# Another order at both ends of a conditioned mixture-of-experts kernel and at its change of phase

## What was changed

At the start ScalarE's queue loads all of A at once, SyncE's queue loads all eight of the first group's condition blocks behind two pieces of x and one of B, and A is turned ahead of and between the first conditionings; three routings, two combinations of A and two splits of weights change places in the first round, and the order of the batches within a round (BATCH) has two entries swapped. In the last round the second weights' load is issued ahead of the first p and gates, and the gates are turned after the last block of the last product. In the first pair of the second phase VectorE adds products 1 to 3 ahead of the split of the last weights. The last pair's store is cut in three.

```diff
-        BATCH = [(0, 0), (0, 1), (1, 0), (1, 1), (0, 2), (0, 3), (1, 2), (1, 3)]
+        BATCH = [(0, 0), (0, 1), (1, 0), (0, 2), (1, 1), (0, 3), (1, 2), (1, 3)]
 # SyncE
+            def store_last():
+                q = PAIRS - 1
+                rows = out_rows[q * 2 * P:(q + 1) * 2 * P, :].rearrange("(t p) d -> p t d", p=P)
+                for done, tile, first, end in ((5, 1, BANK, D), (6, 0, 0, D), (7, 1, 0, BANK)):
+                    sp.wait_ge(o_done, PROD * q + done)
+                    sp.dma_start(rows[:, tile, first:end], io[q % IOS][:, tile, first:end]
+                                 ).then_inc(stored[q % IOS], 16)
             load_x(0, 0)
+            load_x(0, 1)
+            load_b(0)
             sp.wait_ge(cond_in, 16)
-            load_cond_weights(sp, 0, 0, range(TILES // 2))
-            load_x(0, 1)
-            for m in range(4):
-                load_a(m)
+            load_cond_weights(sp, 0, 0, range(TILES))
             load_x(0, 2)
-            for m in range(4, MC):
-                load_a(m)
             load_x(0, 3)
-            load_b(0)
...
                 else:
+                    load_down_weights(1)
                     load_p(0)
                     spread_gates(0)
-                    load_down_weights(1)
 # ScalarE
-            act.wait_ge(cond_in, 16)
-            load_cond_weights(act, 0, 0, range(TILES // 2, TILES))
+            for m in range(MC):
+                load_a(m)
             for i in range(2):
                 router_hi(i)
-            batch(0, 0)
-            batch(0, 1)
             for m in range(4):
                 a_evict(m)
+            weights_hi(0, 0)
+            batch(0, 0)
+            for m in (4, 5):
+                a_evict(m)
+            batch(0, 1)
+            for m in (6, 7):
+                a_evict(m)
             batch(0, 2)
-            for m in range(4, MC):
-                a_evict(m)
-            weights_hi(0, 0)
             batch(0, 3)
             b_evict(0, 0)
             b_evict(0, 1)
+            weights_hi(0, 1)
             batch(0, 4)
-            weights_hi(0, 1)
...
-                                if m == 0:
+                                if m == (0 if more else 3):
                                     gates_out(q)
 # VectorE, first pair of the second phase
             operand_lo(0, 4)
-            for q in range(PAIRS):
+            add(0, 0)
+            operand_lo(0, 5)
+            operand_lo(0, 6)
+            for j in range(1, 4):
+                add(0, j)
+            weights_lo(1, 6)
+            gate(1)
+            combine(1, S1)
+            combine(1, S2)
+            operand_lo(1, 0)
+            operand_lo(1, 1)
+            add(0, 4)
...
 # TensorE
             for i in range(2):
                 turn_router(i)
+            for m in range(4):
+                turn_a(m)
             condition(0, 0)
+            for m in (4, 5):
+                turn_a(m)
             condition(0, 1)
-            pe.wait_ge(wr_lod, 2)
-            for m in range(4):
+            for m in (6, 7):
                 turn_a(m)
             route(0, 0)
             condition(0, 2)
             route(0, 1)
-            for m in range(4, MC):
-                turn_a(m)
             condition(0, 3)
-            route(0, 2)
             for half in range(2):
                 turn_b(0, half)
             condition(0, 4)
-            route(0, 3)
...
-                            route(q, 4 + m)
+                            if q > 0:
+                                route(q, 4 + m)
+                            elif m == 0:
+                                route(q, 2)
+                                route(q, 3)
+                            else:
+                                route(q, 3 + m)
                         if j == 0 and m == 3:
+                            if q == 0:
+                                route(q, 6)
                             scores_by_rows(q, 0)
...
-                        if j == 6 and m == 0:
+                        if j == 6 and m == (0 if more else 3):
                             turn_gates(q)
```

More of the change, by code:

```diff
@@ L202, in conditioned_moe_kernel @@
         OUT_OF = [(0, 0), (0, 0), (0, 1), (1, 1), (1, 1), (0, 1), (1, 0)]
-        BATCH = [(0, 0), (0, 1), (1, 0), (1, 1), (0, 2), (0, 3), (1, 2), (1, 3)]
+        BATCH = [(0, 0), (0, 1), (1, 0), (0, 2), (1, 1), (0, 3), (1, 2), (1, 3)]
+        AT = {batch: k for k, batch in enumerate(BATCH)}
         A_MADE = {T1: 1, T2: 2, NT4: 3, T3: 4}
@@ L285, in _ @@
         def _(sp):
-            a_rows = lora_a.rearrange("k r d -> (k r) d")
             def load_x(r, k):
@@ L309, in load_cond @@
                              .rearrange("(o b) -> o b", o=1)).then_inc(cond_next[r % 2], 16)
-            def load_a(m):
-                sp.dma_start(a_stage(m), a_rows[m * P:(m + 1) * P, :]).then_inc(a_landed[m], 16)
             def load_b(n):
@@ L505, in _ @@
                     spread_gates(q + 2)
-                store_out(q)
+                if q + 1 < PAIRS:
+                    store_out(q)
+                else:
+                    store_last()
                 if q + IOS < PAIRS:
@@ L509, in _ @@
             for i in range(IOS):
-                sp.wait_ge(stored[i], 16 * len(range(i, PAIRS, IOS)))
+                sp.wait_ge(stored[i], 16 * (len(range(i, PAIRS, IOS)) + (2 if i == (PAIRS - 1) % IOS else 0)))
         @block.gpsimd
@@ L539, in _, with load_a @@
         def _(act):
+            a_rows = lora_a.rearrange("k r d -> (k r) d")
+            def load_a(m):
+                act.dma_start(a_stage(m), a_rows[m * P:(m + 1) * P, :]).then_inc(a_landed[m], 16)
             def router_hi(i):
@@ L549, in a_evict @@
                 nc.scalar.activation(lo_place([B11, T3][m // HK])[:, :, (m % HK) * P:(m % HK + 1) * P],
-                                     bank_a[:, 2 * m % 4, :].rearrange("p (j q) -> p j q", j=JB),
+                                     bank_a[:, (2 * m + 2) % 4, :].rearrange("p (j q) -> p j q", j=JB),
                                      ACT.Copy).then_inc(a_out[0], 1)
@@ L577, in batch @@
                 if BATCH[k][0] == 0:
-                    if r > 0 and k in (0, 4):
+                    if r > 0 and BATCH[k][1] in (0, 2):
                         act.wait_ge(m_ps, HK * (PROD * r + BATCH[k][1] // 2 - 1))
@@ L583, in batch @@
                 else:
-                    act.wait_ge(y_used, STEPS8 * r + {3: 3, 6: 4, 7: 7}[k])
+                    act.wait_ge(y_used, STEPS8 * r + {4: 3, 6: 5, 7: 7}[k])
                 act.wait_ge(y_kept, n + 1)
@@ L691, in _ @@
                                 batch(q, 5 + m)
-                                if m == 1:
+                                if m == (1 if q > 0 else 2):
                                     scores_out(q, 0)
@@ L738, in a_evict @@
                 nc.vector.tensor_copy(lo_place([B21, B22][m // HK])[:, :, (m % HK) * P:(m % HK + 1) * P],
-                                      bank_a[:, (2 * m + 1) % 4, :].rearrange("p (j q) -> p j q", j=JB)
+                                      bank_a[:, (2 * m + 3) % 4, :].rearrange("p (j q) -> p j q", j=JB)
                                       ).then_inc(a_out[1], 1)
@@ L804, in up_combine @@
                     dve.wait_ge(s_made, 8 * q + S_STEP[j, half] - 1)
-                    dve.wait_ge(y_lod, n + {S3: 3, S2: 1, S4: 5}[j] + half)
+                    dve.wait_ge(y_lod, n + AT[{S3: (1, half), S2: (0, half), S4: (0, 2 + half)}[j]] + 1)
                 nc.vector.tensor_tensor(halves(dst, half), halves(a, half), halves(b, half), how).then_inc(s_made, 1)
@@ L917, in _ @@
                 router_lo(i)
-            batch_lo(0, 0)
-            batch_lo(0, 1)
             for m in range(4):
                 a_evict(m)
-            batch_lo(0, 2)
-            for m in range(4, MC):
+            batch_lo(0, 0)
+            for m in (4, 5):
+                a_evict(m)
+            batch_lo(0, 1)
+            for m in (6, 7):
                 a_evict(m)
@@ L926, in _ @@
             weights_lo(0, 0)
-            batch_lo(0, 3)
+            for k in (2, 3, 4):
+                batch_lo(0, k)
             a_combine(T2)
-            a_combine(NT4)
-            batch_lo(0, 4)
-            weights_lo(0, 1)
             for q in range(UPAIRS):
@@ L936, in _ @@
                     if j == 0:
-                        for k in (5, 6, 7):
-                            batch_lo(q, k)
+                        batch_lo(q, 5)
+                        if q == 0:
+                            a_combine(NT4)
+                        batch_lo(q, 6)
+                        if q == 0:
+                            weights_lo(0, 1)
+                        batch_lo(q, 7)
                         rows_of(q, 0)
@@ L993, in _ @@
             operand_lo(0, 4)
-            for q in range(PAIRS):
+            add(0, 0)
[10 more added lines that the diff above has]
+            add(0, 4)
+            operand_lo(1, 2)
+            combine(1, S3)
+            operand_lo(1, 3)
```

(13 more changed lines are left out.)

## The program it belongs to

```python
# x (128, 64, 1024) f32, itok (128,) of 16 conditions, W (16, 64, 64), A (64, 16, 1024), B (64, 1024, 16), Wr (64, 1024)
y = einsum('bct,bcd->bdt', x, W[itok])             # a 64x64 matrix for each item
xf = y.reshape(-1, 1024)
scores = xf @ Wr.T                                 # 64 experts
top_vals, top_idx = top_k(scores, 16)
G = zeros.at[rows, top_idx].set(softmax(top_vals))
h = einsum('nd,krd->nkr', xf, A)                   # 1024 x 1024 in effect
out = x + 2.0 * einsum('nkr,kdr->nd', h * G[:, :, None], B)
```

## Where the time went without the edit

| | before |
|---|---|
| median of 3 runs | 1444.73 us (1443.18 to 1444.84) |
| profiled execution | 1442.69 us, span 1441.0 us |
| TensorE busy | 1403.1 us, 97% |
| VectorE busy | 896.1 us, 62% |
| ScalarE busy | 495.8 us, 34% |
| granted TensorE clock, mean | 0.991 |

### One profiled run, no edit

How to read it: one execution, slowest core, us unless ns; L and a number is a source line. 1 busy time by engine, 2 the same in 40 slices (tenths; PEclk the granted TensorE clock), 3 DMA queues, 4 the chain that set the end, 5 groups by cost and what they waited for, 6 DMA issues and landing times.

```text
span 1441.0 us, 25015 instructions
## 1 busy us (share of the span) xinstructions
PE 1403.1 (97%) x9960; PEld 1149.0 (80%) x9960; DVE 896.1 (62%) x1468; ACT 495.8 (34%) x705; POOL 75.7 (5%) x134
## 2 busy tenths in 40 slices
PE   6899999999999999999999889999999999999998
PEld 5688888888888878888887768888888888888887
DVE  4694662843825627538357777777777777777773
ACT  5454426335344263353454322222222222222220
POOL 1210201102002011020000000000000000000000
PEclk9999999999999999999999989999999999999999
DMA  7215225133342153341427856666656666666651
GB/s 244 79 44 183 82 102 188 63 109 127 117 157 81 58 173 121 115 137 44 162 96 242 290 176 226 226 219 221 215 209 232 213 225 231 221 227 220 212 203 59
DMA packets 157522, 235.99 MB, mean 164 GB/s; under 512 B 9950, under 2 KB 120414, under 8 KB 155870
## 3 DMA queue, kind: packets, MB, share of 16 engines
q1 hardware_dynamic: 153246, 232.36, 46.6%
q0 software_dynamic: 3840, 1.97, 0.5%
q10 hardware_dynamic: 320, 0.07, 0.0%
HBM read 156.76 MB, written 77.59 MB: 163 GB/s over the span
## 4 chain that ended last, share of the span: by engine, by line
PE 91%; DVE 4%; DMA 1%; issue 1%; ACT 1%; SPq 1%; DVEq 0%; ACTq 0%
PE chain_a L1179 24%; PE bank_a L1142 23%; PE bank_bc L1142 16%; PE chain_c L1179 12%; PE chain_b L1179 6%; PE bank_bc L1080 5%; PE bank_bc L1094 3%; PE bank_bc L1095 2%; DMA w_f<-bt_dram 1%; DVE w L787 1%; DMA w_f<-w_dram 1%; DVE slot L812 1%; PE bank_bc L1056 0%; DVE w_f L767 0%; PE bank_bc L1102 0%
## 5 line engine op out<-in xcount | busy, mean ns | idle before, releaser
L1179 PE MATMUL chain_a<-w,op 128*128 128x512 f32 x1536 | 366.1, 391 | 8.2 <-issue 8.2
L1142 PE MATMUL bank_a<-slot,w 128*128 128x512 f32 x1536 | 367.5, 393 | 0.2
L1179 PEld LDWEIGHTS chain_a<-w,op 128*128 128x128 f32 x1536 | 289.7, 189 | 69.0 <-issue 8.6
L1142 PEld LDWEIGHTS bank_a<-slot,w 128*128 128x128 f32 x1536 | 287.1, 189 | 63.5 <-DVE slot L812 3.2
L1142 PE MATMUL bank_bc<-slot,w 128*128 128x512 f32 x1152 | 274.4, 395 | 7.5 <-DVE rows L757 4.7
L1142 PEld LDWEIGHTS bank_bc<-slot,w 128*128 128x128 f32 x1152 | 217.6, 190 | 54.0 <-DVE rows L757 5.1
L1179 PE MATMUL chain_c<-w,op 128*128 128x512 f32 x768 | 184.5, 389 | 0.0
L1179 PEld LDWEIGHTS chain_c<-w,op 128*128 128x128 f32 x768 | 144.1, 188 | 29.9
L913 DVE TENSOR_TENSOR io<-chain_a,io 128x512 f32<-128x512 f32 x128 | 88.3, 690 | 125.4 <-PE chain_a L1179 123.4
L662 ACT ACTIVATE op<-p 128x512 fp32r<-128x512 f32 x96 | 57.1, 627 | 302.9 <-DVE p L876 238.2
L662 ACT ACTIVATE op<-s 128x512 fp32r<-128x512 f32 x128 | 80.6, 632 | 151.5 <-PE chain_a L1179 74.8
(11 more groups left out here) (78 smaller groups left out, 1078.6 us busy)
## 6 DMA issues: line engine op xcount, KB each, us to landing
x_in<-in_x SPq DMA_DIRECT2D x64, 512.0 KB, 4.1
p<-h_dram SPq DMA_DIRECT2D x32, 1024.0 KB, 7.7
gt<-g_dram SPq DMA_DIRECT2D x256, 128.0 KB
io<-in_x SPq DMA_DIRECT2D x32, 1024.0 KB, 5.2
out<-io SPq DMA_DIRECT2D x32, 1024.0 KB, 3.9
h_dram<-out_t SPq DMA_DIRECT2D x96, 256.0 KB, 2.1
h_dram<-out_u SPq DMA_DIRECT2D x8, 1024.0 KB, 4.9
w_f<-in_L_ffn_A SPq DMA_DIRECT2D x8, 512.0 KB, 8.2
```

The costliest lines, as they stand in the source:

```text
L1142: last = nc.tensor.matmul(up_bank(j, m), w7[j][:, a, c, m * P:(m + 1) * P], o[:, b, c % 2, :], start=(first and c == 0 and i == 0), stop=( ...
L1179: last = nc.tensor.matmul(chain_of(q, j), o[:, a, kt, :], w[:, b, kt, :], start=(first and kt == 0 and i == 0), stop=(kt == HK - 1 and i = ...
```

## Measured

Slower: a run takes 0.56% more time than it did.

The changed kernel takes 1451.64 us (1450.46 to 1453.0, 4 runs) where the kernel before takes 1443.95 us on the same chip: a ratio of 1.0056, 95% interval 1.0038 to 1.0073. It is 7.7 us slower; the forecast was 13.5 us faster.

What follows compares the result with a forecast made beforehand. TensorE is busy for 97% of the span, so only its idle gaps can be had back: some 9 us at the change of phase, 3 at the start, 1.5 at the end; 1444.7 - 13.5, about 1431 us, range 1423 to 1438.

Steps and rivals of the forecast that it cites:

- The rounds: From the first round's end to the last round's second product; the forecast change was 0 us.
- The start: Start of the kernel: first product some 4.5 us earlier, 2.2 us less idle, 3.4 us handed back; gain 3 us.
- The idle of 2.2 us: At the start: TensorE idle to go besides the first product's some 4.5 us earlier start.
- The 3.4 us: At the start: time handed back in moved routes and a wait for the seventh batch's split.
- The change of phase: Between the phases: two gaps close, about 9.4 us; later waits about 1 lower net; gain some 9 us.
- New waits in the second phase: Early second phase: waits of 7 to 10 us against 10.5 before, about 1 lower net.
- The late residual: Second phase: first residual starts some 4 us later behind the gates' store; in the slower case it stalls the third product.
- The end: Last store: 256 KB instead of 1 MB, 2.1 us to landing; gain 1.5 us.
- The case for slower: Third and seventh products stall at half clock, condition weights crawl behind A's 4 MB; 1448 us, chance of slower 0.03.

## Review

### Why the prediction was wrong

The main cause of the loss is a swap of two entries in the order in which a round takes its batches, in force in all eight rounds. It puts the routing (the router's matmuls) of one batch, (0, 2), at the end of each round, where the split of that batch can't be done: its buffer is read by the round's last product until that ends. TensorE then stands 1.31 us in each of seven rounds, 9.2 us in all. With the old order put back from the second round on the changed kernel took 1442.77 us instead of 1451.64 and the seven waits were gone; with the new order alone the kernel before took 1453.79 us instead of 1443.96 and had the same seven waits.

- **The rounds: the failed step.** The prediction looked for effects at the start, at the change of phase and at the end, and put the rounds between them at nothing, without a reason. The order of batches stood in the diff, and the wait for a product's end ahead of that batch's split in the kernel. What was left out was to follow the swapped batch through a later round: product ends, 1.06 us on ScalarE, 1.23 us on VectorE, with 1.1 us of conditioning to fill them, so 1.3 us open, times seven. These durations could be had from the trace before. From the end of the first round to the second product of the last one it was 676.26 us before and 685.96 after.
- **The lists are in order.** The next product block reads batches that were split earlier, and still it started only behind the routing, at 148.28 us in the first of these rounds, and so 1.31 us late. The Trainium skill (PSUM — Partial Sum Buffer, Engine vs sequencer instructions) says that ScalarE's and VectorE's queues are strictly first in, first out, and that matmuls start in program order. The trace agrees.
- **The start: the wrong sign.** Forecast was a gain of 3 us: the condition blocks, which the first conditionings need, were to land near 16 us, the first product block was to start some 4.5 us earlier, 2.2 us of idle were to go besides, and 3.4 us were to be handed back in moved routings and a wait. The first conditioning started at 22.9 us, the first product block 2.0 us later than before (38.48 instead of 36.49), and the first round ended 5.7 us later. The blocks came 12.6 us later than before. Of these, 4.0 us are that their issue began at 9.87 instead of 5.84, some 2.6 that this queue issued eight instead of four, and 5.7 that the first issue alone took 6.28 us instead of about 0.6, behind B and x in the same queue and beside A's 4 MB. The first two terms alone would give about 17 us (an estimate from these times), so the term that was mis-sized is the landing of the blocks, and what it lacked is this first issue. The router's weights came later too (TensorE's first matmul at 10.57 instead of 6.12). The idle of 2.2 us seems counted twice: both waits of that length before, ahead of the matmuls at 10.27 and 35.44 us, lie ahead of the first product block and so within its earlier start. The 3.4 us were about right: behind the first product block the first round took 36.9 us instead of 33.2. With the old order of batches back, and half of the blocks issued ahead of x and B and half ahead of A's loads, the first product block started at 34.70 us, against 38.71 with only the old order back, and the first round ended at 71.66 instead of 75.59.
- **A second queue did not take A's loads out of the way.** A's loads were moved to ScalarE's queue, and the router's weights in SyncE's queue took 7.5 us to land instead of 3.8; with A's loads issued only behind half of the condition blocks (and x and B behind the other half) they took 3.8 again. The Trainium skill (DMA: Bandwidth & Descriptors, Issuing engines are not separate DMA queues) says that transfers issued by different engines run on the same 16 DMA engines, and that a second issuing engine saves only issue time. The trace agrees.
- **The change of phase: right in kind, half in size.** The load of the second weights of the second phase went out first, VectorE caught up, and two waits of TensorE ahead of the last products of the first phase, 2.79 and 2.73 us, went together with the slower matmuls behind them, as forecast. New waits in the second phase were forecast at 7 to 10 us, slower matmuls included, and came to about 15: 5.42 us ahead of the first product, which then took 5.04 us instead of 2.88; 2.58 us ahead of the third, then at 4.57 instead of 2.88; and 3.05 us ahead of the seventh. So 4.2 us were gained and not 9. (The forecast's own terms, 9.4 for the two waits that went and about 1 for the later ones, add up to 10.4, of which it took 9.) The late residual, for which the third waits, and the late last weights had been seen. The wait of the first product for the eviction of the gates had not: with the gates turned last, ScalarE's list has that eviction behind the split of weights whose load landed only at 824.04 us. With the gates turned behind the first block of the last product again (and the old order of batches back) the kernel took 1434.15 us, against 1442.77 with only the old order back, so the late turning gave away 8.6 us.
- **The end: right.** Smaller last stores were forecast to give 1.5 us; from the last addition's start to the end of the span it was 3.2 us instead of 5.1.

The forecast's sum of -13.5 us and the +9.3 us of the two profiles differ by 8.7 at the start, 9.7 in the rounds, 4.8 at the change of phase and -0.4 at the end. The case for slower that the prediction named, at 1448 us and with a chance of 0.03, had the late condition blocks and the third product's stall right, but it too held nothing for the rounds.

### What to carry to other kernels

When a table of order is edited for the sake of one round, walk the swapped entry through a middle round: which buffer it writes, who reads that buffer last, and what stands ahead of its consumer on the engine that must not wait. Multiply what stays open by the number of rounds before looking at the ends. And a step moved later to save a wait (the gates' turning) also moves everything that stands behind it in other engines' lists: look for the first consumer there, and at what each list holds ahead of it.

### What was not expected of the hardware

One issue of a 16 KB load took 6.28 us in SyncE's queue, where the seven behind it took about 0.5 us each; it stood behind x and B, in a stretch in which the DMA engines moved around 400 GB/s. In the two other kernels with this order of loads it took 6.19 and 6.27 us. Before, four such issues took 2.47 us together, and 2.48 with the blocks put ahead of B and the second piece of x. Whether the queue's own loads or A's hold the issue up was not tried.

A stop of TensorE does not cost the same clock each time. In the changed kernel twelve matmuls took 5.04 us after 5.42 us of waiting, and 24 took 5.71 us (full speed) after 3.05. In two windows around the first of these stretches the granted clock was 0.77 and 0.75, in one around the second 1.00:

```profile
822.00:828.00 6.00, 0.57 (x4) 0.37 (x3) 3.38 (x4) 3.96 (x6) 0.00 (x0) 0.77 0.31 119
828.00:836.00 8.00, 7.42 (x24) 5.55 (x23) 0.88 (x2) 0.96 (x2) 0.00 (x0) 0.75 0.78 210
...
850.00:856.00 6.00, 2.95 (x14) 2.14 (x13) 5.93 (x10) 2.93 (x5) 0.00 (x0) 1.00 0.25 89
```

(Columns: window, its length, busy us and instructions of TensorE, its weight loads, VectorE, ScalarE and GpSimd, then the granted clock, the DMA share and GB/s.)

In another execution the same wait had another price. These are the 24 matmuls of the seventh product and of the next pair's first, first of the changed kernel with the old order of batches back, then of that with the condition blocks issued first as well:

```profile
841.15 5.72 PE L1219 MATMUL chain_a<-w,op 128*128 128x512 f32 x24 [3.05 <-issue]
```

```profile
841.17 8.56 PE L1221 MATMUL chain_a<-w,op 128*128 128x512 f32 x24 [3.05 <-issue]
```

Over them the granted clock was 1.00 in the first and 0.64 in the second. With the gates turned early the wait was 3.69 us, and the 24 matmuls took 7.34 us at 0.76.

These two kernels, with the gates turned late, spread by 4.8 and 6.3 us from run to run, the one with the gates early by 1.3 us. In the profiles all other stretches repeat within 0.1 us where the code is the same, apart from the start (75.13 to 75.59 us, and 69.67 to 70.39), so the spread probably comes from the change of phase (94.95 to 101.74 us, and 102.27 to 104.12 in the two kernels with the old one). The clock fits: with the blocks first, the three fastest of eight runs, up to 1439.29 us, had a mean granted clock of 0.994 or 0.995, and the five others, from 1440.5 us on, 0.992. What decides the clock in one execution stays open.
